# Input block of a recurrent network: absolute values and high halves of the recurrent weights formed on ScalarE, the fold of the next stage's weights placed between two evictions

### What does this kernel compute?

```python
def _L0_cond_ref(x, h0, Wx, Wh, b):
    Hdim = h0.shape[1]
    xW = jnp.einsum('ntd,dg->ntg', x, Wx) + b
    def step(carry, xw_t):
        prev_h, prev_c = carry
        a = xw_t + prev_h @ Wh
        i = jax.nn.sigmoid(a[:, :Hdim])
        f = jax.nn.sigmoid(a[:, Hdim:2 * Hdim])
        o = jax.nn.sigmoid(a[:, 2 * Hdim:3 * Hdim])
        g = jnp.tanh(a[:, 3 * Hdim:])
        next_c = f * prev_c + i * g
        next_h = o * jnp.tanh(next_c)
        return ((next_h, next_c), next_h)
...
# here: x is 2 x 1024 x 256, Wx and Wh are 256 x 1024; behind this come a Mamba layer
# (its input weights W_in, its RMS norm weights norm_w), attention and a feed-forward part
x = x + _L0_attn_ref(_L0_cond_ref(x, cond_1024, Wx, Wh, b), norm_w, W_in, conv_w, ...)
x = x + _L0_ffn_ref(_L0_cond2_ref(x, ...), ...)
```

### What was edited?

ScalarE computes |Wh| (`ws`) ahead of the second eviction, which VectorE did with a product and a maximum. ScalarE writes the high halves of the scaled weights straight to float16 in three pieces, ahead of the evictions 6, 7 and 8; VectorE's scaling to `ws` and its cast go away, and its three low-half passes multiply `wh` by the scale and subtract the high half in one. These passes stand behind `part(1)` and `part(2)` instead of ahead of them. The fold of `norm_w` into `w_in` moves from the end of ScalarE's work to just ahead of eviction 11. ScalarE's first table is another set, named outright. TensorE's work is untouched.

```diff
--- before.py
+++ after.py
@@ -150,6 +150,9 @@
         raw_loaded, prepared, bias_ready = s.sem("a_raw_loaded"), s.sem("a_prepared"), s.sem("a_bias_ready")
         bank_full, bank_free = s.sem("a_full"), s.sem("a_free")
         scaled, split, rested, parted = s.sem("a_scaled"), s.sem("a_split"), s.sem("a_rested"), s.sem("a_parted")
+        sizes, sc_ready = s.sem("a_sizes"), s.sem("a_sc")
+        SIZES_AT, HIGH_AT, FOLD_AT = 1, 6, 11
+        PIECES = ((0, 4, 1), (4, 6, 0), (6, 8, 1))
         RING = 8
         BUILD_AT, BUILDS = 9, 3
         TB = T // BANK
@@ -215,10 +218,22 @@
 
             @block.scalar
             def _(act):
-                act.preload_act_table(ACT.Identity)
+                act.preload_act_table_set("natural_log_exp_and_others")
                 act.wait_ge(bias_ready, 3)
                 for i in range(TB * G8):
                     tb, g = i // G8, i % G8
+                    if i == SIZES_AT:
+                        act.wait_ge(wh_loaded, 16)
+                        nc.scalar.activation(ws[:, :, :], wh[:, :, :], ACT.Abs).then_inc(sizes, 1)
+                    if HIGH_AT <= i < HIGH_AT + len(PIECES):
+                        lo, hi, half = PIECES[i - HIGH_AT]
+                        act.wait_ge(sc_ready, 2)
+                        nc.scalar.activation(wq[:, 0, :, lo * P:hi * P], wh[:, :, lo * P:hi * P], ACT.Copy,
+                                             scale=sc[:, half:half + 1]).then_inc(split, 1)
+                    if i == FOLD_AT:
+                        act.wait_ge(in_loaded, 16 * 2)
+                        for k in range(KD):
+                            nc.scalar.activation(w_in[:, k, :], w_in[:, k, :], ACT.Copy, scale=norm_w[:, k:k + 1]).then_inc(folded, 1)
                     act.wait_ge(bank_full, i + 1)
                     nc.scalar.activation(xw[:, places(tb), g, :], ps[:, i % RING, :].rearrange("p (l s) -> p l s", l=LB),
                                          ACT.Identity, bias=bias_g[:, g:g + 1],
@@ -230,9 +245,6 @@
                         for n in range((i - BUILD_AT) * BUILDS, min(DIAGONALS, (i - BUILD_AT + 1) * BUILDS)):
                             diagonals(n).then_inc(built, 1)
                 act.wait_ge(built, DIAGONALS)
-                act.wait_ge(in_loaded, 16 * 2)
-                for k in range(KD):
-                    nc.scalar.activation(w_in[:, k, :], w_in[:, k, :], ACT.Copy, scale=norm_w[:, k:k + 1]).then_inc(folded, 1)
                 act.wait_ge(folded, KD)
 
             @block.vector
@@ -252,39 +264,38 @@
                 dve.wait_ge(bias_loaded, 16)
                 for lo, hi, by in ((0, 4, 0.5), (4, 6, 1.0), (6, 8, 0.5)):
                     V.tensor_scalar(bias_g[:, lo:hi], bias[:, lo:hi], by, None, ALU.mult).then_inc(bias_ready, 1)
-                dve.wait_ge(wh_loaded, 16)
-                V.scalar_tensor_tensor(ws[:, :, :], wh[:, :, :], -1.0, wh[:, :, :], ALU.mult, ALU.max).then_inc(chain, 1)
-                dve.wait_ge(chain, 1)
+                dve.wait_ge(sizes, 1)
                 V.tensor_reduce(pmax[:, :], ws[:, :, :].rearrange("p k n -> p (k n)"), AX.X, ALU.max).then_inc(pmax_ready, 1)
                 part(0)
                 dve.wait_ge(wmax_ready, 1)
                 V.tensor_scalar(wmax_c[:, :], wmax[:, :], 2.0 ** -40, 2.0 ** 100, ALU.max, ALU.min).then_inc(chain, 1)
+                dve.wait_ge(chain, 1)
+
+                V.tensor_scalar(pow2[:, :], wmax_c[:, :].bitcast(I32), 0x7F800000, None, ALU.bitwise_and).then_inc(chain, 1)
                 dve.wait_ge(chain, 2)
-
-                V.tensor_scalar(pow2[:, :], wmax_c[:, :].bitcast(I32), 0x7F800000, None, ALU.bitwise_and).then_inc(chain, 1)
-                dve.wait_ge(chain, 3)
                 for col, e in ((0, 267), (1, 266)):
                     V.tensor_scalar(sc[:, col:col + 1].bitcast(I32), pow2[:, :], -1.0, float(e << 23),
-                                    ALU.mult, ALU.add).then_inc(chain, 1)
+                                    ALU.mult, ALU.add).then_inc(sc_ready, 1)
                 V.tensor_scalar(kk[:, :].bitcast(I32), pow2[:, :], -1.0, float((267 + HEXP) << 23),
                                 ALU.mult, ALU.add).then_inc(chain, 1)
                 for col, e in ((0, 13 + HEXP), (1, 13 + HEXP - GEXP)):
                     V.tensor_scalar(gate_scale[:, col:col + 1].bitcast(I32), pow2[:, :], 1.0, -float(e << 23),
                                     ALU.mult, ALU.add).then_inc(chain, 1)
-                dve.wait_ge(chain, 8)
+                dve.wait_ge(chain, 5)
                 dve.wait_ge(ident_loaded, 16)
                 V.tensor_scalar(ident_s[:, :], ident[:, :], kk[:, 0:1], None, ALU.mult).then_inc(scaled, 1)
                 V.tensor_scalar(ident_g[:, :], ident[:, :], kk[:, 0:1], 2.0 ** -GEXP, ALU.mult, ALU.mult).then_inc(scaled, 1)
-                for lo, hi, half in ((0, 4, 1), (4, 6, 0), (6, 8, 1)):
-                    V.tensor_scalar(ws[:, :, lo * P:hi * P], wh[:, :, lo * P:hi * P],
-                                    sc[:, half:half + 1], None, ALU.mult).then_inc(scaled, 1)
-                dve.wait_ge(scaled, 5)
-                V.tensor_copy(wq[:, 0, :, :], ws[:, :, :]).then_inc(split, 1)
-                dve.wait_ge(split, 1)
-                V.tensor_tensor(wq[:, 1, :, :], ws[:, :, :], wq[:, 0, :, :], ALU.subtract).then_inc(split, 1)
-                for n in range(1, len(PAIRS)):
+                dve.wait_ge(wh_loaded, 16)
+                dve.wait_ge(sc_ready, 2)
+                part(1)
+                part(2)
+                for n, (lo, hi, half) in enumerate(PIECES):
+                    dve.wait_ge(split, n + 1)
+                    V.scalar_tensor_tensor(wq[:, 1, :, lo * P:hi * P], wh[:, :, lo * P:hi * P], sc[:, half:half + 1],
+                                           wq[:, 0, :, lo * P:hi * P], ALU.mult, ALU.subtract).then_inc(scaled, 1)
+                for n in range(3, len(PAIRS)):
                     part(n)
-                dve.wait_ge(split, 2)
+                dve.wait_ge(scaled, 2 + len(PIECES))
                 dve.wait_ge(parted, len(PAIRS))
```

### Where does the old version spend its time?

The page is one execution under the profiler, slowest core; times in us unless marked ns, Lnnn a source line. Parts: engine busy times, 40 slices in busy tenths (PEclk is TensorE's granted clock), DMA queues, the critical chain, the costliest instruction groups (busy, mean ns, idle before and its releaser), DMA issues. The chain is left out here.

```text
span 735.7 us, 16779 instructions; the slowest of 8 cores (725.8 to 735.7 us)
## 1 busy us (share of the span) xinstructions
PE 578.9 (79%) x6160; PEld 352.1 (48%) x6160; DVE 536.2 (73%) x1079; ACT 407.9 (55%) x1094; POOL 270.7 (37%) x287
## 2 busy tenths in 40 slices
PE   4968899999947978897776879778775955364998
PEld 2535589998843323332222433225353213253886
DVE  2976665568863789899999979999684586564633
ACT  1375567667742666565774535554467955433431
POOL 0400012111111089886877968885040000000432
PEclk9978879999987999998988989999995988586999
DMA  7511000000001000000000000000393900000000
GB/s 185 141 49 40 4 3 5 5 4 4 4 5 45 1 0 0 1 1 0 1 0 0 0 1 0 0 1 0 89 308 114 295 0 2 0 1 3 1 2 16
DMA packets 12926, 24.55 MB, mean 33 GB/s; under 512 B 3232, under 2 KB 7840, under 8 KB 12832
## 3 DMA queue, kind: packets, MB, share of 16 engines
q1 hardware_dynamic: 12832, 23.34, 10.7%
HBM read 23.07 MB, written 0.26 MB: 32 GB/s over the span
## 5 line engine op out<-in xcount | busy, mean ns | idle before, releaser
L1181 POOL TENSOR_TENSOR hc<-hh,cb 128x512 f32<-128x512 f32 x126 | 164.4, 1320 | 60.8 <-DVE hh L1347 54.8
L965 PE MATMUL ps_y<-hc,ident 128*128 128x512 f32 x256 | 142.8, 654 | 21.9 <-POOL hc L1181 20.6
L1072 ACT ACTIVATE ps_a<-dt,a_neg 128x512 f32<-128x512 f32 x128 | 87.0, 688 | 52.7 <-DVE hh L1347 49.3
L965 PEld LDWEIGHTS ps_y<-hc,ident 128*128 128x128 f32 x256 | 47.3, 203 | 87.2 <-POOL hc L1181 71.4
L486 POOL TENSOR_TENSOR hf<-og,tc 128x62 f32<-128x62 f32 (+2 forms) x66 | 21.0, 318 | 157.6 <-ACT tc L470 115.8
L1347 DVE TENSOR_TENSOR_SCAN hh<-ps_a,state,bx 128x512 f32<-128x512 f32 x64 | 77.9, 1265 | 0.3 <-DVE bx L1299 0.2
L1347 DVE TENSOR_TENSOR_SCAN hh<-ps_a,bx 128x512 f32<-128x512 f32 x64 | 74.8, 1205 | 1.9 <-ACT ps_a L1072 1.6
L1299 DVE TENSOR_TENSOR bx<-uu,ps_r 128x1536 f32<-128x1536 f32 x31 | 54.1, 1744 | 15.6 <-ACT b L1064 14.7
L377 PE MATMUL ps_if<-h,wq 128*128 128x32 f16 (+3 forms) x1728 | 57.0, 178 | 8.5 <-DVE h L512 7.3
L377 PEld LDWEIGHTS ps_if<-h,wq 128*128 128x128 f16 x1728 | 49.9, 97 | 22.4 <-DVE h L512 21.8
L470 ACT ACTIVATE tc<-gates 128x60 f32<-128x60 f32 (+3 forms) x112 | 28.6, 255 | 31.2 <-DVE gates L545 30.4
(11 more groups left out here) (453 smaller groups left out, 1312.5 us busy)
## 6 DMA issues: line engine op xcount, KB each, us to landing
g_h<-in_h1T SPq DMA_DIRECT2D x1, 4096.0 KB, 25.2
g_h<-in_h2T SPq DMA_DIRECT2D x1, 4096.0 KB, 17.9
w_f<-in_w_f SPq DMA_DIRECT2D x2, 1024.0 KB, 12.1
w_ada<-in_w_ada SPq DMA_DIRECT2D x1, 1536.0 KB, 7.7
xT<-in_xT SPq DMA_DIRECT2D x2, 512.0 KB, 9.1
wx<-in_Wx SPq DMA_DIRECT2D x2, 512.0 KB, 10.7
wh<-in_Wh SPq DMA_DIRECT2D x1, 1024.0 KB, 12.1
w_in<-in_w_in SPq DMA_DIRECT2D x1, 1024.0 KB, 8.8
```

What stands on the lines that cost most here:

```text
L965: nc.tensor.matmul(ps_y[:, c, :], ident[:, :], hc[:, c, :], start=False, stop=n == DS - 1, skip_group_check=True).then_inc(S["y"], 1)
L1072: nc.scalar.activation(ps_a[:, i % 2, :], dt[:, j, c, :], ACT.Exp, scale=a_neg[:, c, n:n + 1]).then_inc(S["ab"], 1)
L1181: nc.gpsimd.tensor_tensor(hc[:, c, :], hh[:, r % 2, c, :], cb[:, r % 3, :], ALU.mult).then_inc(S["hc"], 1)
```

### How fast was the old version?

| | before |
|---|---|
| median of 3 runs | 735.79 us (735.47 to 736.68) |
| profiled execution, its own time | 737.49 us |
| its span (slowest core, core 2) | 735.7 us |
| spans of the cores 0 to 7 | 729.0, 732.4, 735.7, 731.5, 735.0, 735.0, 733.0, 725.8 us |
| mean granted clock of TensorE, cores 0 to 7 | 0.904, 0.904, 0.900, 0.908, 0.900, 0.900, 0.902, 0.905 |
| PE busy (share of the span) | 578.9 us (79%) |
| DVE busy | 536.2 us (73%) |
| ACT busy | 407.9 us (55%) |
| POOL busy | 270.7 us (37%) |

### What happened to the run time?

About level: a run takes 0.35% more time than it did.

The changed kernel takes 738.72 us in the median of 21 executions (736.83 to 764.42), the kernel before 736.17 us (734.96 to 761.88) beside it: ratio 1.0035, with a 95% interval from 1.0025 to 1.0046. It is slower by 2.6 us. The profiled execution took 740.37 us; the spans of its eight cores run from 724.5 to 738.6 us, and core 3 is the slowest.

What follows compares the result with a forecast made beforehand. VectorE's load was taken as the bound before the change; its 2.83 us saving would be lost to evictions delayed by the fold. The sum, between -0.1 and +0.5 us, gave 736.0 us, range 733.8 to 737.6.

Steps and rivals of the forecast that it cites:

- VectorE bounds the stage before the change: Stage before the recurrence: VectorE's splitting ends last, TensorE done at 42.6 us, recurrence begins at 48.6 us on core 2.
- its saving would be lost to the late fold: ScalarE's 2.19 us fold behind the GpSimd wait delays later evictions; core 2 would start at 48.46 instead of 48.57 us.
- The weighing of the cores: Recurrence start: no gain on core 2, 1.2 us later on core 5; core 2 sets the end by only 0.7 us.
- Costs behind the stage: After the recurrence's start: no cost in the sum; TensorE's gap and the clock granted after it stay nearly unchanged.
- The other side: GpSimd's 6.9 us wait shortens, ScalarE folds in slack, VectorE's saving arrives whole: 733.0 us; chance of faster 0.25.

Runs made afterwards that it cites:

- first group: Four kernels on one chip: changed kernel with fold last 1.0008, ahead of eviction 9 1.0003, or doubled 1.0064; kernel before with only the fold moved 1.0000.
- second chip: Second group: changed kernel with fold ahead of eviction 9 and two VectorE memsets, 0.9984; kernel before with four tiny ScalarE copies, 0.9995.
- third group: Run beside the kernel before: changed kernel unaltered 1.0000, with two VectorE memsets 1.0031, with fold ahead of eviction 9 unpadded 1.0015.

### Why was the prediction wrong?

The forecast was no change, 736.0 us with a range from 733.8 to 737.6. Measured were 738.7 us, slower by 0.35%.

**The main cause is the place of the fold.** The fold of the next stage's input weights (2.2 us on ScalarE) was put ahead of eviction 11, and so behind ScalarE's wait of 4 to 5 us for GpSimd's convolution values. From there on ScalarE has no slack, all later evictions come 2.1 us later, and VectorE, which had 2.5 us less to do, stands idle for 2.88 + 0.42 us instead. With one number changed, so that the fold stands ahead of eviction 9 and of that wait, the ratio to the kernel before fell from 1.0035 to 1.0003, and the recurrence stage began 2.0 us earlier (counted from the end of VectorE's scaled identity, 21.33 against 23.30). With the fold put back behind ScalarE's last diagonal the ratio was 1.0008. With 2.0 us more of ScalarE copies at the late place it rose to 1.0064, 2.1 us more.

**That VectorE bounds the stage before the change, and that its saving would be lost to the late fold: right.** VectorE ends last there on seven of eight cores. The prediction put 2.83 us of scaling and cast on VectorE's chain (2.5 us net, since the low-half passes take 2.60 us where the subtraction took 2.29), and said that eviction 13 would set the end, with 5.69 us behind it. In the changed kernel the split behind eviction 13 starts at 43.11 and the next stage at 48.82 on core 3: 5.71 us. TensorE's granted clock between 10 and 40 us was 1.00 on all cores in both traces and played no part.

**The weighing of the cores failed.** The prediction worked out a shift of -0.1 us for the slowest core of the trace, of 1.2 us for the core behind it, and joined them to "between -0.1 and +0.5 us", because the first set the end by 0.7 us. It took the spans of one execution for a property of the cores. In 27 executions of the kernel before, the slowest core was one of seven, none of them more than five times, and the means of the eight cores lie between 729.5 and 731.2 us. What one core loses counts as much as what another does, and the shift must be averaged. The prediction's own rule (start at the later of the old start and the first diagonal + 13.7 us), applied to all eight cores of the trace of before, gives 47.57 us instead of 46.68, a loss of 0.9 us, not 0.2. That alone would have given 736.7 us, which is still inside the range: the larger part of the miss is the term behind the stage, below.

**The first diagonal was taken to stay where it was; it moves in steps.** ScalarE's first diagonal waits for two small products on GpSimd (128x16 and 128x4 elements). In all eleven traces each of them ends 0.06 to 0.17 us, mostly 0.06 or 0.07, behind the end of a VectorE pass, so the first diagonal falls on the grid of VectorE's passes. Behind the end of VectorE's scaled identity it came at 8.74 us on 15 cores, at 9.98 on eight and at 11.13 on one in the three traces with the old order of VectorE's work, a mean of 9.25; in the eight with the new order it came at 9.86 us on 62 cores and at 7.51 on two, a mean of 9.79. The 128x16 product took 0.2 to 1.2 us with the old order and mostly 1.0 to 1.8 with the new. The Trainium skill, "GPSIMD Engine Reference", section "Specifications", says that GpSimd's SBUF interfaces are shared with VectorE, with contention from VectorE instructions that have two SBUF inputs. The traces agree: VectorE's passes in question (the rests, the lows and the low halves) have two inputs in SBUF. Whether the fold alone costs anything in the old kernel depends on this draw. In the run with only the fold moved to eviction 11, seven cores drew 8.7 us; there the chains of ScalarE (22.5 us) and VectorE (22.6) end nearly level, and the ratio was 1.0000 (0.9983 to 1.0017). In the changed kernel nearly every core has 9.86 us, and ScalarE's chain ends at 23.6. No run moved the VectorE passes alone, so this share of about 0.5 us is read from traces and not isolated.

**Costs behind the stage were put at nothing, and this is the larger miss; here the account stays open.** The prediction's sum ends with the start of the recurrence. The stage of the changed kernel starts 0.6 to 1.0 us late, and 2.6 us were measured (1.8 to 3.4 us by the interval). The kernel with the early fold shows the same gap: its stage starts 1.4 us earlier than before, and its time is that of before. By the mean span of the eight cores, 1.6 to 1.9 us come back behind the stage's start in each of the four kernels with the changed input stage and VectorE's shortened program, and 0.1 us in the kernel with only the fold moved. A part is shown: VectorE's program is two instructions shorter, later stages stand elsewhere in it, and three of them change by -0.37, +0.44 and +0.33 us, with one wait of 0.80 us for VectorE's own queue where there was one of 0.56 for the barrier. With two tiny VectorE instructions added, all of these go back. The Trainium skill, "Runtime: NRT & Kernel Launch", section "Instruction fetch mechanics", says that a taken branch whose target lies outside the window already fetched has to wait for a fetch; the wait named here stands behind a branch in VectorE's own program, in both kernels, and so far the trace agrees; whether the branch's target lay outside the window no run shows. With those two added, the early-fold kernel was at 0.9984 (0.9972 to 0.9996) and nothing was left over behind the stage (its mean span was 1.0 us below that of the kernel before, and its stage started 0.85 us sooner than in the other kernel traced on that chip), which would fit a larger part or the whole. But it ran on a chip where TensorE's clock was lowered in the input stage, its interval overlaps that without them (0.9988 to 1.0018), and the changed kernel with the two added was no faster than without them when both ran beside each other (mean spans of 738.1 and 736.8 us, with mean clocks down to 0.845). Four more instructions on ScalarE cost nothing that was measured (0.9995, 0.9974 to 1.0015). The runs beside each other had intervals of 0.4% and more. About 0.4 us of the 1.6 to 1.9 are shown, the rest is not explained.

**The other side, "VectorE's saving arrives whole" at 733.0 us:** this was the forecast's way out, that GpSimd's idle time of 6.9 us would shorten with VectorE's load. It is 6.7 to 7.6 us in the changed kernel (6.9 to 8.9 before), but with VectorE's load unchanged and only the fold moved it was 6.8 to 7.5 us, so the saving on VectorE did not shorten it. Even with the fold ahead of that wait the whole saving did not come: VectorE still waits 0.80 and 0.42 us for evictions 11 and 13, which stand behind ScalarE's diagonals.

### What carries over to other kernels?

Work moved "among the evictions" is free only on the side of a wait where the engine is idle: mark the engine's longest wait first, put the new work ahead of it, and follow what every later instruction of that engine releases. A slowest core of one trace is a draw; work out the shift for every core and take the mean. And a change of a fraction of a per cent should be tried with the program lengths of all engines kept: here two instructions fewer on VectorE changed three later stages by 0.3 to 0.4 us each, in both directions.

### What did the runs show of the hardware?

- GpSimd's cast of 128x4096 elements is recorded with 3.65 us and is followed, in the changed kernel, by 6.7 to 7.6 us in which the profile shows nothing that the engine waited for. Together that is 10.3 to 11.2 us. Its products of 128x512 elements take 1.32 us each, 2.6 ns an element of a row, and 4096 of them would be 10.6 us. The cast probably runs on through the idle time; this is an estimate, and no run moved the cast. If so, it is the cast of `sel` that ScalarE waits for, with two small products behind it.
- Two small GpSimd products end right behind the end of a VectorE pass with two inputs in SBUF, 0.06 to 0.17 us behind it, in all 88 core traces. A GpSimd product of 128x16 elements took 0.2 to 1.9 us, by where it fell among these passes.
- The absolute values took 1.90 us on ScalarE against 2.29 us on VectorE, and the largest value was no earlier for it: VectorE's reduction started 2.35 us behind the landing of the weights before, and 1.96 to 3.08 us behind it (2.38 as a mean) in the changed kernel. Both wait for that transfer, and ScalarE has to finish its eviction first.
- TensorE's granted clock in the input stage was 1.00 in the traces of the first group, 0.81 to 0.88 between 20 and 30 us on the second chip, and 0.81 on 12 of 24 cores (1.00 on the others) in the third group, on a chip of the same number as in the first: a lower clock is no fixed mark of one chip. The kernel before took 736.58, 738.52 and 747.46 us in the three. Only runs of one group can be compared at this size of effect.
